# Embedding rows by table scan and by gather: slices of 14 rows instead of 10, a fourth table scanned whole, and 12 tiles of a fifth field copied row by row

## The chip, the cores and the metric

One Trainium2 chip, one of its cores. The metric is the device time of one execution in microseconds; several executions are timed, and one is profiled. Engines: TensorE (PE: matmuls; PEld: its weight loads), VectorE (DVE), ScalarE (ACT), GpSimd (POOL), SyncE (SP, which only issues DMAs). TensorE's clock has two levels, 1.2 and 2.4 GHz, which the profile shows as the granted clock (0.5 and 1.0).

## The reference

```python
ue = user_emb[user_ids]                      # B = 2048, 64 columns, 125000 rows
ie = item_emb[item_ids]                      # the same
se = jax.vmap(lambda t, idx: t[idx], in_axes=(0, 1), out_axes=1)(
         sparse_tables, sparse_features)     # 26 tables of 12500 rows x 64
concat = jnp.concatenate([ue, ie, se.reshape(B, -1)], axis=-1)   # 2048 x 1792
h = jax.nn.relu(concat @ W1 + b1)            # 128 hidden
return jax.nn.sigmoid(h @ W2 + b2)           # 2048 x 1
```

All arrays are float32. An id beyond its table is clamped to the last row; a negative id counts from the end.

## The kernel before

The batch is 16 tiles of 128 rows, four quads of four tiles. The 28 fields (user, item, 26 sparse) are 14 chunks of two fields, 128 features each. Two ways bring the rows of a field into SBUF.

*Gather.* GpSimd issues one indirect DMA (L207) for each field and tile: 128 rows of 256 bytes, one to each partition. Chunks 0 to 11 come that way into a ring of four buffers `x`, in order; so do tiles 12 to 15 of field 22 (the list `rest`). That is 388 gathers.

*Scan.* Fields 25, 24, 23 (16 tiles each) and 22 (12 tiles), the list `SCANS`, 60 tiles in all. SP loads the table (L198) in 10 slices. Each of 125 partitions holds 100 consecutive rows, and a slice is 10 of them, 640 floats (`REACH` = 10). ScalarE rounds a slice to float32r (`high_part`, L349), VectorE takes the rest (`low_part`, L248). For a tile, TensorE spreads the wanted ids over the partitions (`spread`, L391), VectorE compares them with what each partition holds in each slice (`masks`, L256, three mask buffers), and TensorE multiplies mask by table: 10 slices x 2 halves (one PSUM bank each) x high and low part, 40 matmuls of 320 columns (`scan_tile`, L405). This picks the 10 rows among which the wanted one is. VectorE multiplies them by a one-hot row (`select`, L268, one for each bank) and adds up (`add_up`, L277). `scan_tile(n)` waits until both banks of the tile before are read. Before a new table its slices' high and low parts are made while the last tile of the old one is scanned.

*Groups.* For each chunk and quad there is a group `j`: four transposes (`turn`, L428), a copy by ScalarE (`move`, L357), and a matmul with the chunk of `W1` that adds into the PSUM bank `h_ps` of the quad (`multiply`, L436). The last quad of the last gathered chunk is four groups of one tile. A small planner with the costs `SCAN_US`, `GROUP_US`, `GATHER_US`, `LEAD_US` puts groups behind the scanned tiles, up to two behind each (`after[n]`), when their rows should be there; what is left follows the scan (`left`). In TensorE's order `multiply(j - 1)` and `turn(j)` stand behind tile n; the other engines follow the same lists. At the end come the bias and ReLU of each quad (`relu`, L362), 32 small matmuls with `W2` (L465) and the sigmoid.

Each engine runs its own list in order and waits on semaphores. SP issues its loads in order; a slice of the next table waits until the low part of the same slice is made.

Of the kernel before, what the change touches and what calls it, by code (L numbers as in the profile page):

```python
# [13 lines left out]
P = 128  # L14
# [6 lines left out]
MASKS = 3  # L21

SCANS = [(25, 16), (24, 16), (23, 16), (22, 12)]

REST_BEFORE = 5

REACH = 10
MAGIC = 12582912.0

SCAN_US, GROUP_US, GATHER_US, LEAD_US = 6.2, 1.8, 1.25, 14.0
# [3 lines left out]
SCANNED = 1  # L35
BLOCKS = [(0, 0)]

def rec_mlp(nc, user_ids, item_ids, sparse_ids, user_emb, item_emb, sparse_tables, W1, b1, W2, b2,
# [11 lines left out]
    first_scanned = fields - len(SCANS)  # L51
    scanned_chunks = len(SCANS) // per_chunk
    gathered_chunks = chunks - scanned_chunks
    slices = 10
    holders = sparse_vocab // (REACH * slices)
# [4 lines left out]
    assert holders * REACH * slices == sparse_vocab and holders <= P and REACH == slices  # L60
    assert sorted(f for f, _ in SCANS) == list(range(first_scanned, fields)) and len(SCANS) % per_chunk == 0

# [4 lines left out]
    scan_at = {(SCANS[a][0], t): n for n, (a, t) in enumerate(scan)}  # L67
    last_of_table = {n for n, (a, t) in enumerate(scan) if t == SCANS[a][1] - 1}
    rest = [(f, t) for f, count in SCANS for t in range(count, tiles)]

    ready = []
    for c in range(gathered_chunks):
        for q in range(quads):
            at = LEAD_US + GATHER_US * (per_chunk * TOGETHER * (c * quads + q + 1) + len(rest) * (c >= REST_BEFORE))
            if (c, q) == (gathered_chunks - 1, quads - 1):
                ready += [(at, 0, (c, q * TOGETHER + t, 1)) for t in range(TOGETHER)]
            else:
                ready.append((at, 0, (c, q * TOGETHER, TOGETHER)))
    for c in range(gathered_chunks, chunks):  # L80
        for q in range(quads):
            tile = range(q * TOGETHER, (q + 1) * TOGETHER)
            need = [scan_at[f, t] for f in (per_chunk * c - 2, per_chunk * c - 1) for t in tile if (f, t) in scan_at]
            ready.append((0.0, max(need) + 1, (c, q * TOGETHER, TOGETHER)))
    jobs, after = [], [[] for _ in scan]
    now = LEAD_US
    for n in range(len(scan)):
        now += SCAN_US
        for _ in range(2):
            may = [r for r in ready if r[0] <= now and r[1] <= n]  # L90
            if may:
                ready.remove(may[0])
                jobs.append(may[0][2])
                after[n].append(len(jobs) - 1)
                now += GROUP_US
    ready.sort(key=lambda r: (r[0] > 0, r[0], r[1]))
# [4 lines left out]
    opens = [min(job_at[c, t] for c in range(chunks) for t in range(q * TOGETHER, (q + 1) * TOGETHER)) for q in range(quads)]  # L101
    closes = [max(job_at[c, t] for c in range(chunks) for t in range(q * TOGETHER, (q + 1) * TOGETHER)) for q in range(quads)]
    close_order = sorted(range(quads), key=lambda q: closes[q])
    assert all(jobs[j][2] == TOGETHER for j in opens)

    with ExitStack() as ctx:
# [14 lines left out]
        field_rows = sb("field_rows", [P, tiles, fields], U32)  # L121
        wanted = sb("wanted", [P, tiles, len(SCANS)])
# [7 lines left out]
        held = sb("held", [P, slices])  # L130
# [8 lines left out]
        x_scan = [sb(f"x_scan{c}", [P, tiles, P]) for c in range(scanned_chunks)]  # L139
        xt = [sb(f"xt{k}", [P, TOGETHER * P]) for k in range(2)]  # L140
        table = sb("table", [holders, slices, cols])
        high = sb("high", [holders, slices, cols], F32R)
        low = sb("low", [holders, slices, cols], F32R)
        mask = [sb(f"mask{m}", [holders, slices, P], F32R) for m in range(MASKS)]
        picked = [sb(f"picked{k}", [P, REACH, emb]) for k in range(2)]
# [13 lines left out]
        table_loaded = [sem(f"table_loaded_{k}") for k in range(slices)]  # L159
# [7 lines left out]
        gathered_rest = sem("gathered_rest")  # L167
# [16 lines left out]
        def x_of(c):  # L184
            return x[c % RING] if c < gathered_chunks else x_scan[c - gathered_chunks]
# [3 lines left out]
        @block.sync  # L189
        def _(sp):  # L190
            sp.dma_start(pair_ids[:, 0, :], user_ids.rearrange("(p t) -> p t", p=P)).then_inc(pair_loaded, DMA_INC)  # L191
            for a, (f, _) in enumerate(SCANS):
                rows = sparse_tables[f].rearrange("(p r) e -> p (r e)", p=holders)
                for k in range(slices):
                    if a > 0:

                        sp.wait_ge(low_ready, (a - 1) * slices + k + 1)
                    sp.dma_start(table[:, k, :], rows[:, k * cols:(k + 1) * cols]).then_inc(table_loaded[k], DMA_INC)  # L198

            sp.wait_ge(y_ready, 1)  # L200
            sp.dma_start(out.rearrange("(p t) a -> p (t a)", p=P), y[:]).then_inc(stored, DMA_INC)
            sp.wait_ge(stored, DMA_INC)

        @block.gpsimd
        def _(pool):
            def gather(source, offset, rows, to, done):
                nc.gpsimd.indirect_dma_start(  # L207
                    out=to, out_offset=None, in_=source,
                    in_offset=bass.IndirectOffsetOnAxis(ap=rows, axis=0), element_offset=offset,
                ).then_inc(done, DMA_INC)  # L210

            pool.wait_ge(pair_rows_ready, 1)
            for c in range(gathered_chunks):
                if c == 1:
                    pool.wait_ge(field_rows_ready, 1)
                if c == REST_BEFORE:
                    for f, t in rest:
                        at = (f + 2) % per_chunk * emb
                        gather(sparse_rows, f * sparse_vocab * emb, field_rows[:, t, f:f + 1],
                               x_of((f + 2) // per_chunk)[:, t, at:at + emb], gathered_rest)  # L220
                for q in range(quads):
                    if c >= RING:

                        pool.wait_ge(turned, job_at[c - RING, q * TOGETHER] + 1)
                    for t in range(q * TOGETHER, (q + 1) * TOGETHER):
                        last = (c, q) == (gathered_chunks - 1, quads - 1)
                        done = gathered_last[t % TOGETHER] if last else gathered[c % RING][q]
                        for n in range(per_chunk):
                            to = x[c % RING][:, t, n * emb:(n + 1) * emb]
                            if c == 0:  # L230
                                gather((user_emb, item_emb)[n], 0, pair_rows[:, n, t:t + 1], to, done)
                            else:
                                f = c * per_chunk + n - 2
                                gather(sparse_rows, f * sparse_vocab * emb, field_rows[:, t, f:f + 1], to, done)

        @block.vector
        def _(dve):
# [7 lines left out]
            def low_part(a, k):  # L245

                dve.wait_ge(high_ready, a * slices + k + 1)
                nc.vector.tensor_tensor(low[:, k, :], table[:, k, :], high[:, k, :], ALU.subtract).then_inc(low_ready, 1)  # L248

            def masks(m):  # L250

                dve.wait_ge(ids_spread, m + 1)
                if m >= MASKS:
                    dve.wait_ge(picked_ready, 2 * (m - MASKS) + 2)
                nc.vector.tensor_tensor(mask[m % MASKS][:], spread_ps[:holders, :P].unsqueeze(1).broadcast_to([holders, slices, P]),  # L256
                                        held[:holders, :].unsqueeze(2).broadcast_to([holders, slices, P]),
                                        ALU.is_equal).then_inc(mask_ready, 1)

            def select(n, k):  # L260
# [4 lines left out]
                if n >= 2:  # L265

                    dve.wait_ge(selected, n - 1)
                nc.vector.tensor_tensor(picked[n % 2][:, s, :], pick_ps[k][:, :half].rearrange("p (s e) -> p s e", e=emb),  # L268
                                        one_hot[:, t, a, s].unsqueeze(2).broadcast_to([P, REACH // 2, emb]),
                                        ALU.mult).then_inc(picked_read, 1)  # L270

            def add_up(n):
                a, t = scan[n]
                f = SCANS[a][0]
                at = (f + 2) % per_chunk * emb
                dve.wait_ge(picked_read, 2 * n + 2)
                nc.vector.tensor_reduce(x_of((f + 2) // per_chunk)[:, t, at:at + emb], picked[n % 2][:].rearrange("p s e -> p e s"),  # L277
                                        AXIS.X, ALU.add).then_inc(selected, 1)
# [9 lines left out]
            for a, (f, _) in enumerate(SCANS):  # L288
                nc.vector.tensor_scalar(wanted[:, :, a], wrap_fields[:, :, f], 0.0, float(sparse_vocab - 1), ALU.max, ALU.min).then_inc(scan_step, 1)
            dve.wait_ge(scan_step, len(SCANS))  # L290
            nc.vector.tensor_scalar(reach_a[:], wanted[:], (REACH - 1) / 2, 1.0 / REACH, ALU.subtract, ALU.mult).then_inc(scan_step, 1)
            dve.wait_ge(scan_step, len(SCANS) + 1)
            nc.vector.tensor_scalar(reach_b[:], reach_a[:], MAGIC, None, ALU.add).then_inc(scan_step, 1)
            dve.wait_ge(scan_step, len(SCANS) + 2)
            nc.vector.tensor_scalar(reach_f[:], reach_b[:], MAGIC, None, ALU.subtract).then_inc(scan_step, 1)
            dve.wait_ge(scan_step, len(SCANS) + 3)
            dve.wait_ge(consts_loaded, 2 * DMA_INC)
            nc.vector.tensor_copy(reach_of[:], reach_f[:]).then_inc(scan_ready, 1)
            nc.vector.tensor_copy(eye_r[:], eye[:]).then_inc(scan_ready, 1)  # L299
            nc.vector.tensor_scalar(held[:], numbers[:, :slices], numbers[:, REACH:REACH + 1], None, ALU.add).then_inc(scan_step, 1)  # L300
# [204 lines left out]
```

## Time and profile before

| | |
|---|---|
| median of 3 runs | 511.17 us (510.27 to 511.81) |
| profiled execution: time, span | 511.8 us, 510.0 us |
| granted TensorE clock, mean | 0.976 |
| TensorE busy | 454.1 us (89%) |
| GpSimd busy | 373.0 us (73%) |
| VectorE busy | 248.7 us (49%) |
| ScalarE busy | 63.5 us (12%) |

Matmuls are pipelined: the listed duration of one is longer than the distance to the next. The distance comes from the chain of work, in which consecutive instructions of one line are one piece. "Issue" is time in which an engine waited for nothing that the profile shows.

### The profile page before, as it was taken

How to read it: one execution, taken by the hardware profiler on the slowest of the kernel's cores; microseconds unless marked ns; L12 is line 12 of the kernel's file. 1: busy time of each engine (PE TensorE's matmuls, PEld its weight loads, DVE VectorE, ACT ScalarE, POOL GpSimd, SP SyncE). 2: the span in 40 equal slices, each digit the busy share in tenths (PEclk: the TensorE clock that was granted, in tenths of full speed). 3: DMA queues.
4: the chain of work that ended last, by engine and by line, in shares of the span. 5: the costliest groups of instructions: out<-in, count | busy, mean ns of one | idle time of the engine just before them, and what ended most of it. 6: DMA issues, size and time to landing. Idle time of an engine off the chain costs nothing.

```text
span 510.0 us, 6924 instructions
## 1 busy us (share of the span) xinstructions
PE 454.1 (89%) x2834; PEld 417.4 (82%) x2834; DVE 248.7 (49%) x298; ACT 63.5 (12%) x106; POOL 373.0 (73%) x392
## 2 busy tenths in 40 slices
PE   0069999999979999999898999999999899998986
PEld 0059899899969988988797889898989788897975
DVE  4445445544494544535529454445547645255130
ACT  0320000000050001000005000000004110000022
POOL 5777777777777777777777777777777777777750
PEclk9987999999998999999999999999999899999998
DMA  7545533333244534422234542233343433333330
GB/s 157 138 144 147 130 28 28 26 28 26 28 62 147 120 26 29 27 28 27 27 28 68 148 114 26 28 28 26 27 29 25 27 26 28 27 28 27 27 25 1
DMA packets 20751, 27.20 MB, mean 53 GB/s; under 512 B 7464, under 2 KB 9512, under 8 KB 20720
## 3 DMA queue, kind: packets, MB, share of 16 engines
q0 software_dynamic: 12416, 12.74, 30.6%
q1 hardware_dynamic: 5488, 12.82, 6.6%
q10 hardware_dynamic: 2816, 1.21, 1.1%
q8 instruction: 22, 0.36, 0.3%
q14 instruction: 9, 0.07, 0.0%
HBM read 26.73 MB, written 0.01 MB: 52 GB/s over the span
## 4 chain that ended last, share of the span: by engine, by line
PE 86%; SPq 4%; issue 3%; DMA 3%; DVE 2%; ACT 2%
PE pick_ps L405 70%; PE h_ps L436 11%; PE xt_ps L428 5%; SPq L198 4%; DMA table<-L_rec_sparse_tables_dram 3%; DVE picked L268 2%; ACT xt L357 1%; PE spread_ps L465 1%; PE spread_ps L391 1%; DVE low L248 0%; ACT high L349 0%; SPq L191 0%; ACT y L381 0%
## 5 line engine op out<-in xcount | busy, mean ns | idle before, releaser
L207 POOL DMA_INDIRECT x<-L_rec_sparse_tables_dram,field_rows x352 | 336.1, 955 | 107.3 <-issue 106.7
L405 PE MATMUL pick_ps<-high,mask 125*128 125x320 f32 x1200 | 365.0, 319 | 25.8 <-DVE picked L268 9.5
L405 PE MATMUL pick_ps<-low,mask 125*128 125x320 f32 x1200 | 359.2, 314 | 0.0
L405 PEld LDWEIGHTS pick_ps<-high,mask 125*128 125x128 f32 x1200 | 230.7, 192 | 29.7 <-issue 24.3
L405 PEld LDWEIGHTS pick_ps<-low,mask 125*128 125x128 f32 x1200 | 231.1, 193 | 0.0
L268 DVE TENSOR_TENSOR picked<-pick_ps,one_hot 128x320 f32<-128x320 f32 x120 | 53.4, 486 | 222.9 <-PE pick_ps L405 222.8
L256 DVE TENSOR_TENSOR mask<-spread_ps,held 125x1280 fp32r<-125x1280 f32 x60 | 88.9, 1481 | 0.0
L357 ACT COPY xt<-xt_ps 128x512 f32<-128x512 f32 (+1 forms) x59 | 33.3, 564 | 412.2 <-PE xt_ps L428 412.1
L277 DVE TENSOR_REDUCE x_scan<-picked 128x64 f32<-128x640 f32 x60 | 77.2, 1287 | 2.0
L436 PE MATMUL h_ps<-xt,w 128*128 128x512 f32 (+1 forms) x118 | 61.4, 602 | 8.2 <-ACT xt L357 8.2
L428 PEld LDWEIGHTS xt_ps<-eye,x 128*128 128x128 f32 x192 | 23.9, 141 | 24.5 <-issue 24.5
L248 DVE TENSOR_TENSOR low<-table,high 125x640 fp32r<-125x640 f32 x40 | 30.6, 819 | 13.4 <-ACT high L349 13.4
L391 PE MATMUL spread_ps<-eye_r,reach_of 128*125 128x128 f32 x60 | 14.3, 238 | 19.8 <-DVE eye_r L299 10.9
L428 PE MATMUL xt_ps<-eye,x 128*128 128x128 f32 x192 | 29.3, 273 | 0.0
L391 PEld LDWEIGHTS spread_ps<-eye_r,reach_of 128*125 128x125 f32 x60 | 11.6, 193 | 20.1 <-DVE eye_r L299 10.9
L349 ACT CAST high<-table 125x640 fp32r<-125x640 f32 x40 | 26.2, 723 | 13.5 <-DMA table<-L_rec_sparse_tables_dram 13.4
L436 PEld LDWEIGHTS h_ps<-xt,w 128*128 128x128 f32 x118 | 18.0, 191 | 11.8 <-ACT xt L357 11.8
L207 POOL DMA_INDIRECT x<-in_L_rec_user_emb_dram,pair_rows x16 | 15.8, 987 | 7.6 <-issue 4.6
L207 POOL DMA_INDIRECT x<-in_L_rec_item_emb_dram,pair_rows x16 | 17.1, 1066 | 4.9 <-issue 4.9
L428 PEld LDWEIGHTS xt_ps<-eye,x_scan 128*128 128x128 f32 x32 | 4.0, 141 | 4.2 <-issue 4.2
L428 PE MATMUL xt_ps<-eye,x_scan 128*128 128x128 f32 x32 | 4.8, 273 | 0.0
L207 POOL DMA_INDIRECT x_scan<-L_rec_sparse_tables_dram,field_rows x4 | 3.8, 945 | 1.2 <-issue 1.2
(25 smaller groups left out, 18.7 us busy)
## 6 DMA issues: line engine op xcount, KB each, us to landing
table<-L_rec_sparse_tables_dram SPq DMA_DIRECT2D x40, 312.5 KB
x<-L_rec_sparse_tables_dram,field_rows POOLq DMA_INDIRECT x352, 3.4
w<-in_L_rec_W_dram ACTq DMA_DIRECT2D x1, 896.0 KB, 22.5
x<-in_L_rec_user_emb_dram,pair_rows POOLq DMA_INDIRECT x16, 4.2
x<-in_L_rec_item_emb_dram,pair_rows POOLq DMA_INDIRECT x16, 4.3
field_ids<-n_r_sparse_features_dram ACTq DMA_DIRECT2D x1, 208.0 KB, 5.1
eye<-eye_dram ACTq DMA_DIRECT2D x1, 64.0 KB, 3.6
x_scan<-L_rec_sparse_tables_dram,field_rows POOLq DMA_INDIRECT x4, 3.8
```

Source lines behind the costliest of these rows:

```text
L198: sp.dma_start(table[:, k, :], rows[:, k * cols:(k + 1) * cols]).then_inc(table_loaded[k], DMA_INC)
L207: nc.gpsimd.indirect_dma_start(out=to, out_offset=None, in_=source, in_offset=bass.IndirectOffsetOnAxis(ap=rows, axis=0), element_offset=o ...
L248: nc.vector.tensor_tensor(low[:, k, :], table[:, k, :], high[:, k, :], ALU.subtract).then_inc(low_ready, 1)
L256: nc.vector.tensor_tensor(mask[m % MASKS][:], spread_ps[:holders, :P].unsqueeze(1).broadcast_to([holders, slices, P]), held[:holders, :].u ...
L268: nc.vector.tensor_tensor(picked[n % 2][:, s, :], pick_ps[k][:, :half].rearrange("p (s e) -> p s e", e=emb), one_hot[:, t, a, s].unsqueeze ...
L277: nc.vector.tensor_reduce(x_of((f + 2) // per_chunk)[:, t, at:at + emb], picked[n % 2][:].rearrange("p s e -> p e s"), AXIS.X, ALU.add).th ...
L349: nc.scalar.copy(high[:, k, :], table[:, k, :]).then_inc(high_ready, 1)
L357: nc.scalar.copy(xt[j % 2][:, :size], xt_ps[:, :size]).then_inc(moved, 1)
L391: nc.tensor.matmul(spread_ps[:holders, :P], reach_of[:, t, a:a + 1].broadcast_to([P, holders]), eye_r[:], start=True, stop=True).then_inc( ...
L405: mm = nc.tensor.matmul(pick_ps[b][:, :half], mask[n % MASKS][:, k, :], part[:, k, b * half:(b + 1) * half], start=(k == 0 and part is hig ...
L428: mm = nc.tensor.transpose(xt_ps[:, t * P:(t + 1) * P], x_of(c)[:, first + t, :], eye[:])
L436: nc.tensor.matmul(h_ps[q][:, at:at + count * P], w1[:, c, :], xt[j % 2][:, :count * P], start=(j == opens[q]), stop=(job_at_end(j, q))).t ...
```

## The change

- Slices: 7 slices of 14 rows (896 floats) on 128 partitions, 98 rows to a partition; the last partition has 54, and GpSimd first sets the rest of it to zero (`tail_clear`). A tile is 28 matmuls of 448 columns. Each load of a slice is two DMAs (112 and 16 partitions, or 112, 15 and 1).
- First tiles: the first three tiles are scanned together, slice by slice (`scan_first`), as the slices become ready; tiles 1 and 2 use the banks of `h_ps`. Four masks are made at the start (`MASKS` = 4), later ones two tiles ahead. The small loads are reordered: `W1`, the biases and `W2` go to SP behind the first table, and ScalarE copies the identity.
- Banks: a tile waits for each of the two banks by itself.
- Field 22 is scanned whole: 64 tiles. GpSimd issues 372 gathers.
- Field 21: tiles 0 to 7 are copied row by row by SP, tiles 8 to 11 by ScalarE. Each row is a DMA of 256 bytes whose address comes from a register. Registers are loaded 16 at a time from `offsets`, which VectorE computes behind tile 3. SP issues a third of its copies behind each of the tables 24, 23 and 22; ScalarE issues up to 16 behind each `move`.
- The sum over the 14 rows reads a contiguous dimension (`picked` is now [128, 64, 14]).
- At most one group behind a tile; the heads of the quads that close early are done among the left-over groups.

```diff
-MASKS = 3
-SCANS = [(25, 16), (24, 16), (23, 16), (22, 12)]
-REACH = 10
-SCAN_US, GROUP_US, GATHER_US, LEAD_US = 6.2, 1.8, 1.25, 14.0
+FIRST = 3
+MASKS = 4
+SCANS = [(25, 16), (24, 16), (23, 16), (22, 16)]
+SINGLE_FIELD = 21
+SP_TILES, ACT_TILES = 8, 4
+AT_ONCE = 16
+ACT_SHARE = 12
+REACH = 14
+SLICES = 7
+SPREAD = 112
+SCAN_US, GROUP_US, GATHER_US, LEAD_US = 5.8, 1.4, 1.25, 13.0
...
-        for _ in range(2):
-            may = [r for r in ready if r[0] <= now and r[1] <= n]
-            if may:
+        may = [r for r in ready if r[0] <= now and r[1] <= n and n >= FIRST - 1]
+        if may:
...
+        def row_copies(queue, which, at):
+            _, starts = nc.values_load_multi_w_load_instructions(
+                offsets[0:1, at:at + AT_ONCE], [which], min_val=0, max_val=(sparse_vocab - 1) * row_bytes,
+                skip_runtime_bounds_check_because="VectorE has put them between the first and the last row")
+            for n, start in enumerate(starts, at):
+                t, p = n // P, n % P
+                queue.dma_start(place(SINGLE_FIELD, t)[p:p + 1, :].bitcast(mybir.dt.uint8),
+                                single_table[bass.ds(start, row_bytes)].rearrange("(a n) -> a n", a=1)).then_inc(copied[t], DMA_INC)
...
@@ SP
-                    sp.dma_start(table[:, k, :], rows[:, k * cols:(k + 1) * cols]).then_inc(table_loaded[k], DMA_INC)
+                    for first, end, rows in load_parts(k):
+                        sp.dma_start(table[first:end, k, :rows * emb], table_rows(f, first, end, k, rows)).then_inc(table_loaded[k], DMA_INC)
+                if a == 0:
+                    sp.dma_start(w1[:], W1.rearrange("(c p) n -> p c n", p=P)).then_inc(w1_loaded, DMA_INC)
...
+                    sp.dma_start(single_ids[:], scan_order_ids).then_inc(single_ids_loaded, DMA_INC)
+                else:
+                    sp.wait_ge(offsets_ready, 1)
+                    share = P * SP_TILES // AT_ONCE
+                    for n in range(share * (a - 1) // (len(SCANS) - 1), share * a // (len(SCANS) - 1)):
+                        row_copies(sp, mybir.EngineType.SP, n * AT_ONCE)
...
@@ VectorE
+            low_part(0, 0)
+            for m in range(FIRST):
+                masks(m)
+            low_part(0, 1)
+            masks(FIRST)
+            for k in range(2, SLICES):
+                low_part(0, k)
...
                 add_up(n)
-                if n + MASKS < len(scan):
-                    masks(n + MASKS)
+                if n == FIRST:
+                    dve.wait_ge(single_ids_loaded, DMA_INC)
+                    wrapped(single_ids[:], single_wrap[:], sparse_vocab, 4)
+                    nc.vector.tensor_scalar(single_wrap[:], single_wrap[:], 0.0, float(sparse_vocab - 1), ALU.max, ALU.min).then_inc(single_step, 1)
+                    dve.wait_ge(single_step, 1)
+                    nc.vector.tensor_scalar(offsets[:], single_wrap[:], float(row_bytes), None, ALU.mult).then_inc(offsets_ready, 1)
+                if n == 0:
+                    masks(MASKS)
+                elif FIRST <= n and n + 2 < len(scan):
+                    masks(n + 2)
...
@@ ScalarE
                 for j in after[n]:
                     move(j)
+                    for at in range(j * ACT_SHARE, (j + 1) * ACT_SHARE):
+                        if at % AT_ONCE == 0 and at < P * ACT_TILES:
+                            act.wait_ge(offsets_ready, 1)
+                            row_copies(act, mybir.EngineType.Activation, P * SP_TILES + at)
...
@@ TensorE
+            def scan_slice(n, k):
+                for b in range(2):
+                    if k == 0 and n >= FIRST:
+                        pe.wait_ge(picked_read, (2 * (n - 1) if n > FIRST else 0) + b + 1)
+                    for part in (high, low):
+                        mm = nc.tensor.matmul(banks_of(n)[b][:, :half], mask[n % MASKS][:, k, :], part[:, k, b * half:(b + 1) * half],
+                                              start=(k == 0 and part is high), stop=(k == SLICES - 1 and part is low))
...
+            def scan_first():
+                for k in range(SLICES):
+                    pe.wait_ge(low_ready, k + 1)
+                    for n in range(FIRST):
+                        if k == 0:
+                            pe.wait_ge(mask_ready, n + 1)
+                        scan_slice(n, k)
...
+                for f, t in singles:
+                    if f in fields_of(c) and first <= t < first + count:
+                        pe.wait_ge(copied[t], P * DMA_INC)
```

By the planner's lists, the new kernel has groups behind 51 of the 64 tiles, one each: behind tiles 2, 3, 4, 6, 7, then not behind 5, 8, 11, 14, 17, 31, 38, 41, 44, 47 and 50. Eight groups are left over: chunk 12 of the last quad, chunk 11 of quads 0, 1, 2, and four single tiles. Before, 53 groups stood behind tiles (two behind seven of them, none behind 14), and six were left over.

## Rows read from the trace of the kernel before

**Rows 1.** The page: TensorE's busy time (share, instructions), granted clock in 40 slices.
```profile
PE 454.1 (89%) x2834; PEld 417.4 (82%) x2834; DVE 248.7 (49%) x298; ACT 63.5 (12%) x106; POOL 373.0 (73%) x392
...
PEclk9987999999998999999999999999999899999998
```

**Rows 2.** The chain that ended last, 260 to 300 us: start, length, what.
```profile
262.57 5.87 PE pick_ps L405 x40
268.44 0.06 PE spread_ps L391
268.50 0.91 PE h_ps L436 x2
269.41 0.44 PE xt_ps L428 x4
...
277.13 2.18 issue
...
289.06 5.59 PE pick_ps L405 x38
...
295.71 4.36 PE pick_ps L405 x28
```

**Rows 3.** The same chain at the first change of table.
```profile
148.76 3.53 issue
152.29 8.70 PE pick_ps L405 x40
```

**Rows 4.** The same chain at the start.
```profile
20.13 15.74 DMA table<-L_rec_sparse_tables_dram
...
49.13 6.11 PE pick_ps L405 x40
```

**Rows 5.** The same chain at the end.
```profile
487.87 4.40 PE pick_ps L405 x30
...
494.24 1.13 PE h_ps L436 x2
...
496.48 1.12 PE h_ps L436 x2
...
503.65 4.20 PE spread_ps L465 x32
```

**Rows 6.** Gathers by source line: ns min/median/max, first and last start; landing.
```profile
L207 POOL DMA_INDIRECT x<-L_rec_sparse_tables_dram,field_rows x352: 940/944/1585, 46.1 to 493.2; - x176
...
DMA to landing us min/median/max: 2.4/3.4/8.0
```

**Rows 7.** The page, DMA queue of SP: packets, MB, share of 16 engines.
```profile
q1 hardware_dynamic: 5488, 12.82, 6.6%
```

**Rows 8.** Timeline of VectorE at the start: start, length, what, [idle before].
```profile
10.29 0.20 DVE L298 CAST reach_of<-reach_f 128x64 fp32r<-128x64 f32 x1 [1.23 <-DMA numbers<-numbers_dram]
```

**Rows 9.** Groups by line: out<-in, shapes, count | busy us, mean ns | idle before.
```profile
L256 DVE TENSOR_TENSOR mask<-spread_ps,held 125x1280 fp32r<-125x1280 f32 x60 | 88.9, 1481 | 0.0
L277 DVE TENSOR_REDUCE x_scan<-picked 128x64 f32<-128x640 f32 x60 | 77.2, 1287 | 2.0
...
L268 DVE TENSOR_TENSOR picked<-pick_ps,one_hot 128x320 f32<-128x320 f32 x120 | 53.4, 486 | 222.9 <-PE pick_ps L405 222.8
...
L248 DVE TENSOR_TENSOR low<-table,high 125x640 fp32r<-125x640 f32 x40 | 30.6, 819 | 13.4 <-ACT high L349 13.4
...
L242 DVE TENSOR_TENSOR wrap_fields<-wrap_fields,field_ids 128x416 f32<-128x416 f32 x1 | 0.6, 593 | 0.0
...
L240 DVE TENSOR_SCALAR wrap_fields<-field_ids 128x416 f32<-128x416 int32 x1 | 0.4, 378 | 3.1 <-DMA field_ids<-n_r_sparse_features_dram 3.1
```

**Rows 10.** DMA issues of SP and ScalarE: source line (first three), and timelines.
```profile
L198 SPq DMA_DIRECT2D table<-L_rec_sparse_tables_dram x3: 290/337/360, 1.2 to 1.9; - x3
...
508.17 0.38 SPq L201 DMA_DIRECT2D out_dram<-y  x1
...
1.16 0.48 ACTq L330 DMA_DIRECT2D field_ids<-n_r_sparse_features_dram  x1
```

More of the change, by code:

```diff
@@ L67, in rec_mlp, with fields_of, scans_for, gathers_for @@
     scan_at = {(SCANS[a][0], t): n for n, (a, t) in enumerate(scan)}
+    singles = [(SINGLE_FIELD, t) for t in range(SP_TILES + ACT_TILES)]
     last_of_table = {n for n, (a, t) in enumerate(scan) if t == SCANS[a][1] - 1}
[L69 to L84, printed above, removed]
+    def fields_of(c):
+        return [per_chunk * c - 2 + n for n in range(per_chunk)]
+    def scans_for(c, first, count):
+        return [scan_at[f, t] for f in fields_of(c) for t in range(first, first + count) if (f, t) in scan_at]
+    def gathers_for(c, first, count):
+        return [(f, t) for t in range(first, first + count) for f in fields_of(c) if (f, t) not in scan_at and (f, t) not in singles]
+    parts = [(c, q * TOGETHER, TOGETHER) for c in range(chunks) for q in range(quads)]
+    final = max(n for n, part in enumerate(parts) if gathers_for(*part))
+    parts[final:final + 1] = [(parts[final][0], parts[final][1] + t, 1) for t in range(TOGETHER)]
+    ready, count = [], 0
+    for part in parts:
+        count += len(gathers_for(*part))
+        ready.append((LEAD_US + GATHER_US * count if gathers_for(*part) else 0.0, max(scans_for(*part), default=-1) + 1, part))
     jobs, after = [], [[] for _ in scan]
@@ L138, in rec_mlp @@
         x = [sb(f"x{r}", [P, tiles, P]) for r in range(RING)]
-        x_scan = [sb(f"x_scan{c}", [P, tiles, P]) for c in range(scanned_chunks)]
+        x_kept = [sb(f"x_kept{c}", [P, tiles, P]) for c in range(kept)]
         xt = [sb(f"xt{k}", [P, TOGETHER * P]) for k in range(2)]
[L141 to L145, printed above, removed]
+        table = sb("table", [P, SLICES, cols])
+        high = sb("high", [P, SLICES, cols], F32R)
+        low = sb("low", [P, SLICES, cols], F32R)
+        mask = [sb(f"mask{m}", [P, SLICES, P], F32R) for m in range(MASKS)]
+        picked = [sb(f"picked{k}", [P, emb, REACH]) for k in range(2)]
+        single_ids = sb("single_ids", [1, len(singles) * P], I32)
+        single_wrap = sb("single_wrap", [1, len(singles) * P])
+        offsets = sb("offsets", [1, len(singles) * P], I32)
         relu_h = sb("relu_h", [P, B])
@@ L210, in gather @@
                 ).then_inc(done, DMA_INC)
+            nc.gpsimd.memset(table[P - 32:, :, :].rearrange("p k c -> p (k c)")[:, in_last * emb:], 0.0).then_inc(tail_clear, 1)
             pool.wait_ge(pair_rows_ready, 1)
-            for c in range(gathered_chunks):
-                if c == 1:
+            for j, (c, first, count) in enumerate(parts):
+                q = first // TOGETHER
+                if j == quads:
                     pool.wait_ge(field_rows_ready, 1)
[L216 to L234, printed above, removed]
+                if RING <= c < kept_from:
+                    pool.wait_ge(turned, job_at[c - RING, first] + 1)
+                if count == 1:
+                    done = gathered_last[first % TOGETHER]
+                else:
+                    done = gathered[c % RING][q] if c < kept_from else gathered_kept[c - kept_from][q]
+                for f, t in gathers_for(c, first, count):
+                    if c == 0:
+                        gather((user_emb, item_emb)[f + 2], 0, pair_rows[:, f + 2, t:t + 1], place(f, t), done)
+                    else:
+                        gather(sparse_rows, f * sparse_vocab * emb, field_rows[:, t, f:f + 1], place(f, t), done)
         @block.vector
@@ L307, in _ @@
                                     numbers[:, :REACH].unsqueeze(1).broadcast_to(shape), ALU.is_equal).then_inc(scan_step, 1)
-            dve.wait_ge(scan_step, len(SCANS) + 6)
-            for m in range(MASKS):
-                masks(m)
-                for k in range(m * slices // MASKS, (m + 1) * slices // MASKS):
-                    low_part(0, k)
+            dve.wait_ge(scan_step, 8)
             for n in range(len(scan)):
@@ L316, in _ @@
                 if split:
-                    for k in range(slices - 1):
+                    for k in range(SLICES - 1):
                         low_part(scan[n][0] + 1, k)
@@ L363, in relu @@
                                      bias=b1_col[:, 0:1]).then_inc(relu_ready, 1)
-            for k in range(slices):
+            act.wait_ge(consts_loaded, 2 * DMA_INC)
+            nc.scalar.copy(eye_r[:], eye[:]).then_inc(eye_ready, 1)
+            for k in range(SLICES):
                 high_part(0, k)
@@ L368, in _ @@
                 if n in last_of_table and n + 1 < len(scan):
-                    for k in range(slices):
+                    for k in range(SLICES):
                         high_part(scan[n][0] + 1, k)
@@ L396, in scan_tile @@
                 pe.wait_ge(mask_ready, n + 1)
[L397 to L400 removed]
+                for k in range(SLICES):
                     if t == 0:
[L402 to L410 removed]
+                        pe.wait_ge(low_ready, a * SLICES + k + 1)
+                    scan_slice(n, k)
             def turn(j):
@@ L454, in _, with head @@
                     turn(j)
+            def head(q):
+                pe.wait_ge(relu_ready, close_order.index(q) + 1)
+                pe.wait_ge(mask_ready, len(scan))
+                for t in range(q * TOGETHER, (q + 1) * TOGETHER):
+                    mm = nc.tensor.matmul(spread_ps[:, t:t + 1], relu_h[:, t * P:(t + 1) * P], w2_col[:], start=True, stop=True)
+                if q == close_order[-1]:
+                    mm.then_inc(raw_ready, 1)
             for j in left:
```

210 lines of the change are left out of this document (114 added, 96 removed).

## The prediction

> **What bounds the kernel now.** I read the page's busy times first: TensorE is busy 89% of the span, at the high clock (2.4 GHz) nearly throughout [rows 1]. The chain of waits then shows its rhythm. A scanned tile is 40 matmuls and takes 5.87 us; behind it come 0.06 us of `spread`, and, where a group of gathered rows is worked in, 0.91 us of multiplication and 0.44 us of transposes [rows 2]. A tile with a group thus costs 7.28 us, one without 6.65 us: 295.71 less 289.06, so a gap of 0.78 us, in which TensorE waits for VectorE to read both PSUM banks [rows 2]. The last tile ends at 492.3 (487.87 + 4.40) [rows 5]. At a change of table TensorE also waits 2.2 to 3.5 us for VectorE's low parts, and may fall to the low clock: the tile behind the first change took 8.70 us [rows 2, 3].
>
> The start is the other loss: the chain lies 15.74 us on the load of table 25, and the third tile ends only at 55.2 (49.13 + 6.11) [rows 4]. The end is a serial chain of groups, 2.24 us each (496.48 less 494.24), and 4.20 us of head [rows 5].
>
> GpSimd is nearly a second bound: its gathers follow each other by 1.26 us (447.1 us from 46.1 to 493.2 for 356 of them) [rows 6]. The last starts at 493.2 and lands 3.4 us later; TensorE comes to the last single tiles a few us after that. Both must become shorter for a gain.
>
> **The start.** The queue of SP carried 5488 packets. 40 loads x 125 rows, 256 rows of the ids and the output, and one packet more per engine and transfer (40 x 5 + 2 x 16) make 5488 exactly: a load over 125 partitions ran on 5 of the 16 DMA engines [rows 7]. Loads over 112 and 16 partitions can use all 16, so the table should no longer be what the first tiles wait for. VectorE has the ids and constants at 10.3 [rows 8]. From there: ScalarE copies the identity and the first high part (about 1.3 us), VectorE makes the low part (1.0) and three masks (1.1 each, below), so TensorE has its third mask at 15.9 and is through slice 0 at 17.4. Slice 1 partly at the low clock, 3.5 us; five slices of 12 matmuls at 0.202 us, 12.1 us. Three tiles are done at **33** instead of 55.2; 30 if the constants come earlier, 38 if the loads still limit.
>
> **A scanned tile.** 28 matmuls of 448 columns replace 40 of 320. 5.87/40 is 0.1467 us where 320 columns at 2.4 GHz are 0.1333. If the 0.0134 is paid per matmul, a new one takes 0.200 and a tile 5.60 us; if it grows with the columns, 0.2053 and 5.75. No row has another width back to back at this type, so I take the middle, **5.67**, and keep both. The Trainium skill ("TensorE: Matmul & The Clock Gate", section "Wait — 56ns, not 53.3ns?") has the warm spacing as columns over 2.4 GHz plus 2.5 ns. By that, 320 columns would take 0.136, which the row contradicts; by it the new tile would be an estimated 5.3 us and the forecast some 22 us lower.
>
> VectorE, per tile: `select` reads 320 elements in 0.486 us, `masks` writes 1280 in 1.481, `add_up` reads 640, strided, in 1.287, `low_part` does 640 in 0.819 [rows 9]. At about 1.04 us per 1000 elements and the same fixed part these become 0.62, 1.08 (896), and 1.0 to 1.8 (896, now contiguous: the low end if the stride was what made it two cycles an element, the high if not; I take 1.0), 1.09. The sum of a tile, 3.3 to 4.1 us, stays hidden under 5.67. The wait now concerns each bank by itself, but the longer `select` takes that back: the gap without a group stays 0.75. With a group it is 1.41, as now.
>
> **Table changes.** Six low parts of 1.01 us back to back instead of nine of 0.74, then a `select`: TensorE starts the next table about 8.7 us after the last tile's start instead of 9.5. Beyond the ordinary gap that is 1.6 us where a group lies there (n = 15) and 2.4 where none does (31, 47), 6.4 together; the clock costs between 0 and 2.8 each [rows 3], I take 1.6. Sum **11.3**, much as now.
>
> **A new wait near the start.** `move(0)` on ScalarE is followed by the first row copies, which wait for `offsets_ready`. VectorE gives it only after `add_up(3)` and four operations over 1536 elements on one partition. From rows of 416 elements (0.378 and 0.593) [rows 9] these are about 0.95 + 1.75 + 0.95 + 0.95 = 4.6 us. With the selections of tiles 0 to 3 in front (about 2.2 us each, the first just before the third tile is done, `masks(4)` between), the offsets are ready 12.8 us after the three tiles. Behind the wait stand 16 copies (16 x 0.38 = 6.1 us, from below) and then `move(1)` (0.6); TensorE needs `move(1)` for `multiply(1)` behind tile 4, which it finishes at 13.3. So tile 5 starts at 12.8 + 6.1 + 0.6 + 0.9 + 0.4 = **20.8** us after the three tiles, not at 15: a stall of 6 us, between 4 and 9. I add **2.5** for the low clock after it (0 to 2.8). Later bursts lie behind a move and under the next scan; none stands just in front of tiles 31 and 47.
>
> **The row copies.** 1024 on SP, 512 on ScalarE, each one DMA of 256 bytes. No row shows one. The nearest are SP's loads while the queue was free, 0.29 to 0.36 us, SP's 128-partition output, 0.38, and ScalarE's ids, 0.48 [rows 10]; with 0.04 to the next instruction, 0.33 to 0.52. The 16 register loads of each batch have no row: bounded by nothing and by another 0.3 us, GpSimd's step between two gathers (1.26 less 0.944) [rows 6], per copy. A copy moves one row, so it is nearest to the shortest: I take 0.38 all told. SP starts them at 46 (33 + 12.8), spends some 12 us on its 30 loads of tables 23 and 22, and ends at 58 + 1024 x 0.38 = **447**. TensorE wants the second four tiles of field 21 at about 484: hidden. The cover is gone above (484 - 58 - 2)/1024 = 0.414 us per copy; each 0.01 us more costs 10.2 us.
>
> **Groups and end.** One group at most per tile instead of two. From tile 5 on, 59 tiles x 5.67 = 334.5; 47 gaps with a group x 1.41 = 66.3; 11 without x 0.75 = 8.3; changes 11.3: **420.4**. Scan end: 33 + 20.8 + 2.5 + 420.4 = 476.7. The tail is now 510.0 - 492.3 = 17.7; two more whole groups are left over (+4.5), three heads of 8 matmuls (1.05 us) move between groups, where some 0.5 of each outlasts the copy beside it (+1.6), and the final head shrinks from 4.20 to 1.05 (-3.2): **20.6**. Span **497.3**. The profiled execution took 511.8 for a span of 510.0, and lies 0.6 above the median: 497.3 + 1.8 - 0.6 = 498.5, so **499 us**, 12 below 511.17.
>
> The gathers: 32 of them bring the start of the next to 46.1 [rows 6]; 340 more follow. The new memset of 2816 elements in front takes 0 to 3 us (by VectorE's rate), partly while the ids come in. Last start 46.1 + 339 x 1.26 = 473, landed 477, then a tile's group, ReLU, head and output, about 5 us: span 482. So they do not bind unless the copies on the same DMA engines stretch them: at 1.30 us each the two bounds meet at 497.
>
> **Rivals.**
> *A: SP's copies are the bound (slower).* Mechanism: 1024 issues in a row on one queue. For it: SP's and ScalarE's 128-row transfers cost 0.38 to 0.48, and register loads are unpriced. Against: the five-engine loads cost 0.34. It decides from 0.414, and is slower than before from 0.43. At 0.45 SP ends at 519, the group of tiles 4 to 7 can turn at 521 instead of 484, span 535, time 536; at 0.52 the load of table 22 comes late too and it is above 600. Chance 0.24. 
> *C: no change.* The stretching of gathers by 1536 more DMAs to 1.34 us, or a reduction that stays at two cycles an element with stalls at each table, puts the end at 509 to 513. Chance 0.06.
> *The forecast*, TensorE bound, 490 to 509: chance 0.60.
>
> **Range and chances.** The bounds of start (-3, +5), tile (-4, +5), stall (-2, +3) and clock (-5, +5) around 499 give 485 to 517 and the range takes in B, C and the forecast, with the mild edge of A; most of A stays outside. A measurement tells some 0.3% (1.5 us) from nothing. Faster: 0.60 + 0.10 = 0.70; same 0.06; slower 0.24.
>
> **What the changed profile would show.** Third tile near 33; 28-matmul pieces of 5.6 to 5.75 us in the chain; `add_up` near 1.0; one idle stretch of some 6 us in front of `multiply(1)`, released by ScalarE's move; SP issuing copies until about 447 at 0.38 us each; the last gather near 473; the final groups following each other by 2.24 us without waiting for `copied`. The forecast fails if TensorE waits for `copied` at the end (A), or if the 0.0134 us per matmul is neither fixed nor in proportion.

## The result, and the profile after

The changed kernel takes 579.88 us (577.17 to 580.59, 4 runs) against 510.72 us: ratio 1.135, 95% interval 1.131 to 1.140. The forecast was 499 us, in 485 to 517, so it was wrong in direction and size. Rival A happened.

The page of the changed kernel: span, busy times, granted clock, the queue of SP, and the chain by engine.
```profile
span 575.3 us, 10446 instructions
...
PE 469.6 (82%) x2230; PEld 400.9 (70%) x2230; DVE 279.1 (49%) x303; ACT 62.9 (11%) x95; POOL 366.2 (64%) x377
...
PEclk9996999998999999989999999955999999996557
...
q1 hardware_dynamic: 9178, 14.02, 9.6%
...
SPq 69%; issue 21%; PE 5%; DVE 3%; DMA 1%; ACT 1%; DVEq 0%; ACTq 0%
```
The same line of the page before:
```profile
PE 86%; SPq 4%; issue 3%; DMA 3%; DVE 2%; ACT 2%
```
TensorE, busy 89% of the span before [rows 1] and 86% of its chain, is 5% of the chain now; 69% is SP's queue, and 21% is "issue", mostly the steps between SP's instructions. The granted clock falls twice, to 0.5 near 390 and again at the end; both times TensorE had stood still for the two longest waits below.

Of TensorE's waits these matter here (us in total, times, longest):
```profile
PE pick_ps L491 <- DVE picked L343: 41.6, 13, 27.7
PE xt_ps L533 <- DMA x_kept<-L_rec_sparse_tables_dram: 39.2, 1, 39.2
...
PE h_ps L544 <- ACT xt L440: 10.8, 7, 7.4
```
The second line is the last row copy, 39.2 us in front of the group of tiles 4 to 7. The 27.7 in the first is the change to table 22. The 7.4 is `multiply(1)`, the new wait near the start.

SP's timeline (start, length, line): copies, a table, copies.
```profile
46.15 8.92 SPq L248 DMA_DIRECT2D x_kept<-L_rec_sparse_tables_dram  x18
...
207.88 8.17 SPq L265 DMA_DIRECT2D table<-L_rec_sparse_tables_dram  x15
...
379.70 7.52 SPq L265 DMA_DIRECT2D table<-L_rec_sparse_tables_dram  x15
...
499.87 58.35 SPq L248 DMA_DIRECT2D x_kept<-L_rec_sparse_tables_dram  x122
```
From 44.8 to 558.2 SP waits for others only once, for 0.4 us, and table 22 is asked for at 379.7. Without the two loads (15.8 us) this is 497.6 us for 1024 copies, **0.486 us** each, where the forecast had 0.38 and its limit 0.414.

One copy, by source line (ns min/median/max, first and last start): L248 is the copy, L243 the load of 16 registers.
```profile
L248 SPq ALU_OP  x1024: 32/33/49, 46.0 to 557.9; - x171
L248 SPq MOVE x_kept<-L_rec_sparse_tables_dram x1024: 29/29/38, 46.1 to 557.9; - x171
L248 SPq DMA_DIRECT2D x_kept<-L_rec_sparse_tables_dram x1024: 227/228/444, 46.2 to 558.0; - x171
...
L243 SPq TENSOR_LOAD <-offsets x64: 1142/1233/1402, 44.8 to 550.5; - x64
```
The DMA instruction itself is cheaper than any row of before, 0.228 us against 0.29 to 0.36 [rows 10]. But a copy is three instructions: two register operations (0.03 each) and the three steps from one instruction to the next (0.10 together) bring the distance to the next copy to 0.39, as the chain shows (start, length, what; only its longest pieces are listed):
```profile
60.60 1.23 SPq L243
...
62.42 0.23 SPq L248
62.64 0.04 issue
62.77 0.04 issue
62.81 0.23 SPq L248
...
63.20 0.23 SPq L248
...
68.17 1.24 SPq L243
```
The copies start at 62.42, 62.81 and 63.20. A batch of 16 with its register load takes 7.57 us, from 60.60 to 68.17, or 0.473 each; about every third batch takes 8.0 us.

The groups that answer to [rows 9] (out<-in, shapes, count | busy us, mean ns):
```profile
L343 DVE TENSOR_TENSOR picked<-pick_ps,one_hot 128x448 f32<-128x448 f32 x124 | 105.6, 926 | 201.7 <-PE pick_ps L491 201.7
...
L351 DVE TENSOR_REDUCE x_kept<-picked 128x64 f32<-128x896 f32 x64 | 69.5, 1086 | 2.1
L331 DVE TENSOR_TENSOR mask<-spread_ps,held 128x896 fp32r<-128x896 f32 x64 | 69.0, 1081 | 0.0
L322 DVE TENSOR_TENSOR low<-table,high 128x896 fp32r<-128x896 f32 x28 | 29.3, 1086 | 27.8 <-ACT high L432 27.8
```
Masks and low parts are as forecast (1.08, 1.09), the sum nearly (1.086 against 1.0); the selection is not: 0.926 against 0.62.

A tile in TensorE's timeline (start, length of the pipelined group):
```profile
285.50 1.07 PE L544 MATMUL h_ps<-xt,w 128*128 128x512 f32 x2
...
292.59 1.07 PE L544 MATMUL h_ps<-xt,w 128*128 128x512 f32 x2
```
7.09 us from group to group, against 7.28 before [rows 2]. Less the 1.41 us of the group, 5.67 or 5.68 are left for the tile.

### The profile page after: what moved, and what is told of

Its sections match the earlier page's. It is cut to its first block, busy times and chain, and to the rows that moved or that the text cites. A ratio compares the mean times of both kernels' runs of the same rounds, so it can differ in the third digit from the quotient of the medians.

```text
span 575.3 us, 10446 instructions
## 1 busy us (share of the span) xinstructions
PE 469.6 (82%) x2230; PEld 400.9 (70%) x2230; DVE 279.1 (49%) x303; ACT 62.9 (11%) x95; POOL 366.2 (64%) x377
## 4 chain that ended last, share of the span: by engine, by line
SPq 69%; issue 21%; PE 5%; DVE 3%; DMA 1%; ACT 1%; DVEq 0%; ACTq 0%
SPq L248 52%; SPq L243 14%; SPq L265 3%; PE h_ps L491 2%; DVE picked L343 1%; PE pick_ps L491 1%; DMA table<-L_rec_sparse_tables_dram 1%; PE h_ps L544 1%; PE spread_ps L569 1%; PE xt_ps L533 0%; DVE mask L331 0%; DVE single_wrap L316 0%; DVE x_kept L351 0%; DMA x_kept<-L_rec_sparse_tables_dram 0%; ACT xt L440 0%
## 5 line engine op out<-in xcount | busy, mean ns | idle before, releaser
L286 POOL DMA_INDIRECT x<-L_rec_sparse_tables_dram,field_rows x320 | 309.7, 968 | 97.7 <-issue 97.4
L491 PE MATMUL pick_ps<-high,mask 128*128 128x448 f32 x868 | 328.7, 379 | 44.1 <-DVE picked L343 41.6
L491 PE MATMUL pick_ps<-low,mask 128*128 128x448 f32 x868 | 321.7, 371 | 0.0
L491 PEld LDWEIGHTS pick_ps<-high,mask 128*128 128x128 f32 x868 | 166.5, 192 | 64.4 <-issue 46.5
L343 DVE TENSOR_TENSOR picked<-pick_ps,one_hot 128x448 f32<-128x448 f32 x124 | 105.6, 926 | 201.7 <-PE pick_ps L491 201.7
L491 PEld LDWEIGHTS pick_ps<-low,mask 128*128 128x128 f32 x868 | 166.6, 192 | 12.4
L544 PE MATMUL h_ps<-xt,w 128*128 128x512 f32 (+1 forms) x118 | 62.9, 616 | 10.9 <-ACT xt L440 10.8
L351 DVE TENSOR_REDUCE x_kept<-picked 128x64 f32<-128x896 f32 x64 | 69.5, 1086 | 2.1
L331 DVE TENSOR_TENSOR mask<-spread_ps,held 128x896 fp32r<-128x896 f32 x64 | 69.0, 1081 | 0.0
L322 DVE TENSOR_TENSOR low<-table,high 128x896 fp32r<-128x896 f32 x28 | 29.3, 1086 | 27.8 <-ACT high L432 27.8
L533 PE MATMUL xt_ps<-eye,x_kept 128*128 128x128 f32 x48 | 8.6, 298 | 39.2 <-DMA x_kept<-L_rec_sparse_tables_dram 39.2
L533 PEld LDWEIGHTS xt_ps<-eye,x_kept 128*128 128x128 f32 x48 | 6.7, 154 | 46.1 <-issue 45.9
L432 ACT CAST high<-table 128x896 fp32r<-128x896 f32 x28 | 25.1, 938 | 37.8 <-DMA table<-L_rec_sparse_tables_dram 30.6
L481 PE MATMUL spread_ps<-eye_r,reach_of 128*128 128x128 f32 x64 | 14.6, 238 | 8.5 <-DVE reach_of L369 7.3
L481 PEld LDWEIGHTS spread_ps<-eye_r,reach_of 128*128 128x128 f32 x64 | 12.2, 196 | 9.7 <-DVE reach_of L369 7.3
## 6 DMA issues: line engine op xcount, KB each, us to landing
w<-in_L_rec_W_dram SPq DMA_DIRECT2D x1, 896.0 KB, 13.1
```

What stands on the lines that cost most here:

```text
L286: nc.gpsimd.indirect_dma_start(out=to, out_offset=None, in_=source, in_offset=bass.IndirectOffsetOnAxis(ap=rows, axis=0), element_offset=o ...
L331: nc.vector.tensor_tensor(mask[m % MASKS][:], spread_ps[:, at:at + P].unsqueeze(1).broadcast_to([P, SLICES, P]), held[:].unsqueeze(2).broa ...
L343: nc.vector.tensor_tensor(picked[n % 2][:, :, s].rearrange("p e s -> p s e"), banks_of(n)[k][:, :half].rearrange("p (s e) -> p s e", e=emb ...
L351: nc.vector.tensor_reduce(place(SCANS[a][0], t), picked[n % 2][:], AXIS.X, ALU.add).then_inc(selected, 1)
L481: nc.tensor.matmul(spread_ps[:, at:at + P], reach_of[:, t, SCANS[a][0] - lowest:SCANS[a][0] - lowest + 1].broadcast_to([P, P]), eye_r[:], ...
L491: mm = nc.tensor.matmul(banks_of(n)[b][:, :half], mask[n % MASKS][:, k, :], part[:, k, b * half:(b + 1) * half], start=(k == 0 and part is ...
```

## The experiments

Each line of a diff is against the changed kernel. Ratios are to the kernel before, timed on the same chip.

**No row copies.**
```diff
-    singles = [(SINGLE_FIELD, t) for t in range(SP_TILES + ACT_TILES)]
+    singles = []
```
with `row_copies`, its two callers, and VectorE's offsets taken out.

> No row copies at all: the 12 tiles of field 21 are gathered by GpSimd (384 gathers), everything else as in the changed kernel. Theory S (the rate at which SP issues row copies is what makes the changed kernel slow): the end is set by the gathers, the last starting 12 x 1.26 = 15 us later, at 496, so a span of 503 to 507. Rival R (the new scan itself is slower, above all the selection at 0.93 us instead of 0.49): 520 or more. If the first stall in front of the second move (about 7 us) is due to ScalarE's copies, it is gone.

Measured: 504.41 us, ratio 0.988 (0.983 to 0.993), span 502.3. The last gather starts at 491.95. End of the chain (start, length, what):
```profile
490.70 0.94 POOL x_kept L276
491.95 3.84 DMA x_kept<-L_rec_sparse_tables_dram,field_rows
495.84 0.49 PE xt_ps L513
```
The gathers bound, as theory S has it. The last one started 4 us earlier than expected (see the gathers, below). The stall near the start is gone as well: tile 5 starts at 45.0, in the changed kernel at 56.1. All the rest of the change together, with 384 gathers, is worth 1.2%.

**Six tiles on SP.**
```diff
-SP_TILES, ACT_TILES = 8, 4
+SP_TILES, ACT_TILES = 6, 4
```

> SP copies 6 tiles instead of 8 (768 copies), GpSimd gathers two tiles more (374). Theory S: at 0.484 us per copy SP is through at about 45 + 17 + 372 = 434, the load of the fourth table is no longer late, TensorE waits for no copy, span 502 to 508. Rival D (a copy is slow because the DMA engines and the gathers hold it up, so that fewer copies do not bring the rest in earlier): over 530.

Measured: 508.7 us, ratio 0.996 (0.993 to 0.999), span 505.9. SP's last share:
```profile
300.48 7.00 SPq L265 DMA_DIRECT2D table<-L_rec_sparse_tables_dram  x15
308.98 122.85 SPq L248 DMA_DIRECT2D x_kept<-L_rec_sparse_tables_dram  x256
```
It ends at 431.8; 256 copies take 122.9 us, 0.480 each, as fast or slow as with 1024. No wait for a copy is left, and 25% fewer of SP's copies took away 69 us. The changed kernel shows the same without an edit: its last 122 copies, from 499.87 on, take 58.35 us, 0.478 each, when the last gather (started at 480.8) and ScalarE's last copy (458.6) lie behind. Theory S stands, D falls.

**Other shares.** The same copies, the table earlier.
```diff
-for n in range(share * (a - 1) // (len(SCANS) - 1), share * a // (len(SCANS) - 1)):
+for n in range([0, 21, 36, 64][a - 1], [0, 21, 36, 64][a]):
```

> The same 1024 copies on SP, but their shares between the tables are 21, 15 and 28 batches instead of 21, 21 and 22, so that the load of the fourth table is issued some 47 us earlier. Theory S: the 28 us stall in front of the fourth table goes, SP still issues its last copy at about 558, span 573 to 577. Rival L (the late table is the cost): span near 547.

Measured: 578.36 us (one run), span 576.6. Table 22 is asked for at 333.2, and TensorE's longest waits are now
```profile
PE xt_ps L533 <- DMA x_kept<-L_rec_sparse_tables_dram: 66.8, 1, 66.8
...
PE pick_ps L491 <- DVE picked L343: 17.3, 13, 5.6
```
The 27.7 us wait is gone and the last one has grown from 39.2 by 27.6: the late table was real and cost nothing. Rival L falls.

**Registers loaded once.** The copies fetch the rows of the first batch again and again.
```diff
+            if which not in loaded:
+                _, loaded[which] = nc.values_load_multi_w_load_instructions(
...
+            for n, start in enumerate(loaded[which], at):
```

> Each queue loads its 16 registers once and uses them for all its batches, so 63 of SP's 64 register loads and 31 of ScalarE's 32 are left out; the rows copied are those of the first batch, the number of copies stays. Theory S with its split (0.392 us per copy, 1.2 to 1.4 us per register load of 16): SP ends at about 45 + 17 + 401 = 463 to 466, the stall in front of the fourth table shrinks to under 5 us, span 502 to 510. Rival D (DMA contention sets the pace): SP's step per copy stays above 0.45 and the span above 540.

Measured: 509.84 us (one run), span 508.0.
```profile
46.28 111.94 SPq L251 DMA_DIRECT2D x_kept<-L_rec_sparse_tables_dram  x336
```
336 copies in 111.9 us are 0.333 each, under the 0.392 expected: where the same registers come again, the address arithmetic goes too (16 ALU_OPs on SP instead of 1024). SP ends at 400 instead of 463. 1536 copies at this pace end well ahead of their use, and no wait for one is left. So the number of DMAs was not the limit; what goes with each was. (What this kernel leaves out are the right rows of field 21; only its times mean something.)

**Thirty-two registers a load.**
```diff
-AT_ONCE = 16
+AT_ONCE = 32
```

> 32 registers per load instead of 16, still 1024 and 512 copies. If the 1.23 us of a register load are a fixed cost of one instruction, a copy costs 0.39 + 0.04 + little = 0.44 us, SP ends near 46 + 17 + 450 = 513 and the span is near 530. If they are a cost per register (0.077 us each), nothing changes: a load of 2.4 us, SP's end near 558, span 573 to 578.

Measured: 567.78 us (one run), span 566.0, between both expectations.
```profile
L243 SPq TENSOR_LOAD <-offsets x32: 2064/2129/2209, 44.9 to 529.2; - x32
```
2.129 us for 32 against 1.233 for 16: 0.056 per register and 0.34 fixed. That saves SP 0.01 us per copy, 11 us in all; it ends 14 us earlier, 3 more than this explains. It isn't only a gain: ScalarE's moves, now behind 32 copies, kept TensorE waiting for 36.5 us instead of 10.8.

**ScalarE's copies from group 4 on** (with six tiles on SP).
```diff
-                    for at in range(j * ACT_SHARE, (j + 1) * ACT_SHARE):
-                        if at % AT_ONCE == 0 and at < P * ACT_TILES:
+                    for at in range((j - 4) * ACT_SHARE, (j - 3) * ACT_SHARE):
+                        if at % AT_ONCE == 0 and 0 <= at < P * ACT_TILES:
```

> Six tiles on SP as in the run before, and ScalarE's copies begin behind the move of group 4 instead of group 0. Theory W (the second move waits behind ScalarE's wait for the offsets and its first 16 copies, and TensorE waits for that move): TensorE's wait of 7.4 us and the low clock behind it go, tile 5 starts near 47 instead of 55.8 and the span falls from 505.9 by 7 to 10, to 496 to 499. Rival V (VectorE, which selects the first four tiles late and then makes the offsets, is as late as ScalarE): tile 5 gains 2 us at most, span 503 or more.

Measured: 499.96 us, ratio 0.977 (0.973 to 0.981), span 498.0 against 505.9. Tile 5 starts at 46.3 instead of 55.8. Before this edit the chain near the start was, in the run with six tiles,
```profile
44.20 1.22 ACTq L243
...
52.26 0.59 ACT xt L440
...
52.90 2.08 PE h_ps L544 x2
54.98 0.85 PE xt_ps L533 x4
```
with ScalarE's 16 copies in between and `multiply(1)` and `turn(2)` at the low clock (a granted 0.50 from 52.9 to 55.8; 2.08 and 0.85 us against 0.91 and 0.44 [rows 2]). Theory W stands.

**The selection contiguous** (with six tiles on SP).
```diff
-        picked = [sb(f"picked{k}", [P, emb, REACH]) for k in range(2)]
+        picked = [sb(f"picked{k}", [P, REACH, emb]) for k in range(2)]
...
-nc.vector.tensor_tensor(picked[n % 2][:, :, s].rearrange("p e s -> p s e"),
+nc.vector.tensor_tensor(picked[n % 2][:, s, :],
...
-picked[n % 2][:], AXIS.X, ALU.add)
+picked[n % 2][:].rearrange("p s e -> p e s"), AXIS.X, ALU.add)
```

> Six tiles on SP, and the layout of the picked rows as before the change: the selection writes contiguously, the sum reads with a stride. Theory C (the write with a stride of 56 bytes is what made the selection 0.93 us): the selection takes 0.60 to 0.64 us, the sum rises from 1.09 to about 1.8; the gap without a group shrinks by 0.3 us at 11 places and at the table changes, span 501 to 504. Rival: the selection stays at 0.9 (PSUM reads of 448 columns are what costs), span above 506 since the sum is slower.

Measured: 501.92 us, ratio 0.983 (0.979 to 0.986), span 500.3.
```profile
L343 DVE TENSOR_TENSOR picked<-pick_ps,one_hot 128x448 f32<-128x448 f32 x124 | 71.6, 619 | 184.8 <-PE pick_ps L491 184.8
L351 DVE TENSOR_REDUCE x_kept<-picked 128x64 f32<-128x896 f32 x64 | 112.2, 1753 | 2.1
```
VectorE works 0.05 us more per tile (2 x 0.31 less, 0.67 more) and the kernel is 5.6 us shorter in span, since TensorE waits for the selection and for the sum it does not. Theory C stands.

Where the gain lies, a tile without a group in front of it shows. From one `spread` (L481) to the next, in the run with six tiles:
```profile
82.91 0.22 PE L481 MATMUL spread_ps<-eye_r,reach_of 128*128 128x128 f32 x1
...
89.83 0.22 PE L481 MATMUL spread_ps<-eye_r,reach_of 128*128 128x128 f32 x1
```
and here:
```profile
83.30 0.22 PE L481 MATMUL spread_ps<-eye_r,reach_of 128*128 128x128 f32 x1
...
89.67 0.22 PE L481 MATMUL spread_ps<-eye_r,reach_of 128*128 128x128 f32 x1
```
6.92 and 6.37 us; less 5.67 for the tile, the gap is 1.25 and 0.70. It shrinks by 0.55, nearly by both selections and not by the 0.3 expected, at 11 places. The three table changes cost the same in both runs (12.9 and 12.8 us).

**Both.**

> Six tiles on SP, ScalarE's copies from group 4 on, and the contiguous selection together. If both theories hold the gains add until the gathers bound: 374 gathers, the last starting at 481, give no less than 491 to 493. Span 492 to 497, the first of all that is clearly under the kernel before (ratio 0.97).

Measured: 495.92 us, ratio 0.969 (0.965 to 0.973), span 494.1: the fastest. TensorE now waits in two places for the last gathers:
```profile
PE xt_ps L533 <- DMA x_kept<-L_rec_sparse_tables_dram,field_rows: 1.2, 2, 0.9
```
so both bounds meet there.

## Why the prediction was wrong, by its steps

**The row copies: the step that failed.** It took "0.38 all told", from the shortest DMA rows, and left the registers between nothing and 0.3. Measured: 0.228 for the DMA, 0.164 for the two register operations and the steps between three instructions, 0.077 for the register load, 0.017 for the step behind it and slower batches, together 0.486. The error of 0.106 us is 109 us over 1024 copies. The term had its limit, 0.414, and its slope, 10.2 us for each 0.01, and the likeliest value lay 0.034 below the limit with a bracket of 0.33 to 0.82; such a term should have decided the chances, and A at 0.24 was too little. Rival A itself was priced rightly: with 0.486 its rule (58 + 1024 x 0.486 + 2 + 14) gives a span of 572 against 575.3. Only the late load of table 22 came sooner than it said (at 0.486, not 0.52), and cost nothing.

Rival A also drew on two prices that no row showed.
**Start.** 33 us for three tiles was 29.8, where the `spread` behind their last matmul stands:
```profile
29.82 0.23 PE L481 MATMUL spread_ps<-eye_r,reach_of 128*128 128x128 f32 x1
```
VectorE had the ids and constants at 7.0 instead of 10.3, and TensorE then worked without a pause from 10.5 on: the table no longer limits. That is the prediction's own case of 30, "if the constants come earlier". The gain was 25 us of 55.

**A scanned tile.** 5.67 was right, 0.2026 us per matmul (27 of them from 287.05 to 292.52). The extra over 448 columns at 2.4 GHz is 0.0159, where 320 columns had 0.0134: mostly fixed, partly not. The 2.5 ns (0.0025 us) of the Trainium skill ("TensorE: Matmul & The Clock Gate", section "Wait — 56ns, not 53.3ns?") hold for neither.

**Selection: the second step that failed.** 0.62 was 0.926 because it writes with a stride; without the stride it is 0.619. I had looked at the stride only in the sum, where it also costs time (1.086 against 1.753). The gap without a group became 1.25 instead of 0.75, and most tiles behind one took 0.1 more: 6 us over 11 places. The 0.75 itself rested on a misreading. 6.65 us is from start to start [rows 2], but the chain before lists the tile behind that gap with
```profile
295.71 6.12 PE pick_ps L405 x40
```
instead of 5.87, so the gap was 1.03 in full. Waiting for each bank by itself did gain: with the contiguous selection the gap is 0.70.

**New wait near the start.** Right in place and kind. Tile 5 began 26.0 us after the third tile instead of 20.8 plus 2.5 for the clock (2.8 us from one tile's selection to the next, 8.1 us for the first burst with its load). The three tiles were 3.2 us early and this was 2.7 late, so the two errors cancelled by luck: 55.8 (in the run with six tiles) against 56.3.

**Table changes.** 11.3 was 12.8 in the run with six tiles: from `spread` to `spread` the three steps are 9.74, 13.26 and 10.68 us, ordinary ones 7.08 with a group (the first) and 6.92 without. I wrote that no burst stands in front of tile 31. None does, but a burst with its load and move takes 8 us and a tile 7.1, so the moves had fallen behind: ScalarE's high parts of table 23 begin 3.2 us after tile 31 (245.70 against 242.5), and TensorE waits 5.4 us there. Without copies the longest such wait is 3.3; yet the three changes cost 13.1 there, since the granted clock in the tiles behind them was 0.78, 0.78 and 0.66, against 1.00, 0.74 and 0.80 with six tiles.

**Gathers.** Last start at 480.8 against 473. They began at 4.9 instead of 3.5, and the 33rd started at 49.6 instead of 46.1; the other 340 went at 1.27 us instead of 1.26. The 33rd to the 352nd in the changed kernel, with six tiles on SP, and without copies (ns min/median/max, first and last start):
```profile
L286 POOL DMA_INDIRECT x<-L_rec_sparse_tables_dram,field_rows x320: 941/947/1794, 49.6 to 455.8; - x160
...
L286 POOL DMA_INDIRECT x<-L_rec_sparse_tables_dram,field_rows x320: 940/944/1811, 49.0 to 453.8; - x160
...
L276 POOL DMA_INDIRECT x<-L_rec_sparse_tables_dram,field_rows x320: 940/944/1743, 47.3 to 452.0; - x160
```
They take 406.2 us beside 1536 copies, 404.8 beside 1280 and 404.7 beside none. So the copies stretch the gathers by 0.005 us each at most, 1.5 us in all. The rest of the difference, 2.3 us, is there at the 33rd, which starts when the copies have barely begun.

With the copies hidden the step by step sum gives 497.3 and the run with six tiles has 505.9. The 8.6 us are the gaps without a group (+6.2), the table changes (+1.5), the tail (21.6 from 484.3 on, +1.0), the start (-0.5) and 0.4 that I can't place. With six tiles the change is worth only 0.4% (0.993 to 0.999). The 12 us of the forecast were nearly reached when the first burst was moved (ratio 0.977), and passed when the selection was contiguous too (0.969).

Open: why about every third batch of copies takes 8.0 us and not 7.6, why the first 32 gathers took between 42.6 and 44.7 us in these runs, and why the table changes sometimes bring the low clock and sometimes not.

## What to carry to other kernels

Where work is cut into many small DMAs, count all that the issuing queue executes for one of them (address arithmetic, moves, register loads, the step to each next instruction) and compare the sum with the time that the rest leaves for it; if the plan has a hard limit close to a price that no row shows, that price is the forecast. A wait put into a queue for a side job holds all that stands behind it, here a 0.6 us copy that TensorE needed. Strides belong where nobody waits: a sum that takes 0.7 us longer was free under the next tile's matmuls, while a selection that takes 0.3 us longer cost TensorE 0.55 us in each gap, since it waits for two of them.

## What the runs showed of the hardware

A DMA instruction of one 256-byte row takes SP 0.228 us, less than one over 125 or 128 partitions (0.29 to 0.48), but 0.392 from copy to copy with a computed address. A register load from SBUF costs 0.34 us and 0.056 per register. 1536 such DMAs stretched 319 gather steps by 1.5 us of 405 at most; 1280 of them, by nothing that shows. A VectorE multiplication of 448 elements out of PSUM takes 0.619 us with a contiguous and 0.926 with a result strided by 56 bytes; a sum of 896 elements to 64 takes 1.086 us contiguous and 1.753 when it reads with a stride of 256 bytes.
